# Reciprocal roots of layer norms: Newton steps on VectorE in place of GpSimd's power

**Profile.** The page is one execution under the profiler, slowest core; times in us unless marked ns, Lnnn a source line. Parts: engine busy times, 40 slices in busy tenths (PEclk is TensorE's granted clock), DMA queues, the critical chain, the costliest instruction groups (busy, mean ns, idle before and its releaser), DMA issues. The chain is left out here.

```text
span 1829.1 us, 20183 instructions
## 1 busy us (share of the span) xinstructions
PE 1541.3 (84%) x6412; PEld 1066.4 (58%) x6412; DVE 965.8 (53%) x2341; ACT 409.7 (22%) x978; POOL 791.3 (43%) x867
## 2 busy tenths in 40 slices
PE   3469776799999999999999667989799699798775
PEld 2466454577676677667655325667567466576342
DVE  5699786877876786786562313331422423423321
ACT  2300322232232132232110002123232232232201
POOL 3310375665653554455000007546564564665300
PEclk9589898899999999999989898989999999999885
DMA  6152598564565656557412239646464453554400
GB/s 208 26 186 78 176 333 264 139 188 126 142 183 158 197 153 190 160 164 181 119 48 86 76 110 389 221 120 194 119 183 137 138 167 104 166 159 140 82 12 12
DMA packets 107038, 275.99 MB, mean 151 GB/s; under 512 B 23406, under 2 KB 29611, under 8 KB 106708
## 3 DMA queue, kind: packets, MB, share of 16 engines
q0 software_dynamic: 60576, 194.55, 37.0%
q1 hardware_dynamic: 42559, 75.25, 12.2%
q10 hardware_dynamic: 3806, 5.01, 0.8%
HBM read 252.33 MB, written 22.41 MB: 150 GB/s over the span
## 5 line engine op out<-in xcount | busy, mean ns | idle before, releaser
L1708 POOL DMA_INDIRECT arena<-rel_rows,arena x352 | 346.2, 983 | 207.5 <-issue 80.7
L1927 PE MATMUL PSA<-arena,ROWS 128*128 128x256 f32 x1408 | 358.6, 406 | 83.4 <-issue 44.0
L1458 PE MATMUL PSA<-RES,ROWS 128*128 128x260 f32 x1268 | 325.9, 402 | 60.6 <-DVE RES L1239 58.9
L1927 PEld LDWEIGHTS PSA<-arena,ROWS 128*128 128x128 f32 x1408 | 275.2, 202 | 171.5 <-issue 105.2
L1218 POOL DMA_INDIRECT RES<-h_rows,arena x308 | 301.3, 978 | 148.5 <-PE PSA L1458 78.4
L1458 PEld LDWEIGHTS PSA<-RES,ROWS 128*128 128x128 f32 x1268 | 245.6, 199 | 129.1 <-issue 74.8
L1724 DVE TENSOR_SCALAR ROWS<-iota_f,arena 128x128 f32<-128x128 f32 x352 | 98.6, 300 | 276.2 <-PE PSA L1927 257.8
L1239 DVE TENSOR_TENSOR RES<-RES,PSA 128x520 f32<-128x520 f32 x317 | 217.2, 685 | 6.8 <-DMA RES<-h_rows,arena 6.7
L1876 ACT COPY X<-PSA 128x256 f32 x176 | 65.5, 372 | 447.9 <-PE PSA L1927 447.2
L1412 ACT COPY ACC<-PSA 128x260 f32 x176 | 66.0, 375 | 397.3 <-PE PSA L1458 392.0
L1057 POOL TENSOR_TENSOR sd<-mv,eps 128x2 f32<-128x2 f32 x45 | 8.7, 194 | 327.5 <-DVEq L1051 327.4
(11 more groups left out here) (362 smaller groups left out, 1662.0 us busy)
## 6 DMA issues: line engine op xcount, KB each, us to landing
ROWS<-in_L_gnn_rel_W SPq DMA_DIRECT2D x10, 1024.0 KB, 7.7
arena<-in_L_gnn_rel_W SPq DMA_DIRECT2D x10, 1024.0 KB, 7.7
rel_rows<-arena SPq DMA_DIRECT2D x40, 250.0 KB
arena<-qt SPq DMA_DIRECT2D x16, 585.0 KB
arena<-rel_rows,arena POOLq DMA_INDIRECT x352, 3.7
RES<-h_rows,arena POOLq DMA_INDIRECT x317, 3.8
arena<-in_L_ffn_W SPq DMA_DIRECT2D x16, 256.0 KB, 4.7
arena<-in_L_ffn_W SPq DMA_DIRECT2D x8, 512.0 KB, 9.3
```

The lines of the kernel that those rows point to most:

```text
L1458: ins = pe.matmul(PS[q][:, 0:AW // 2], OH[:, s % UNIT, :], G[s % SLOTS][:, q * (AW // 2):(q + 1) * (AW // 2)], start=False, stop=False, sk ...
L1708: pool.indirect_dma_start(G[:, s % SLOTS2, :], None, m.rel_rows, bass.IndirectOffsetOnAxis(ap=IDX1[:, s:s + 1], axis=0)).then_inc(m.g_ld[s ...
L1927: ins = pe.matmul(SUM[q], OH[:, s % UNIT, :], G[:, r, q * (D // 2):(q + 1) * (D // 2)], start=False, stop=False, skip_group_check=True)
```

**Old kernel.**

- median of 3 runs: 1825.99 us (1823.84 to 1831.11)
- profiled execution, its own time: 1830.88 us
- its span in the profile: 1829.1 us
- TensorE busy (matmuls): 1541.3 us, 84%
- VectorE busy: 965.8 us, 53%
- GpSimd busy: 791.3 us, 43%
- ScalarE busy: 409.7 us, 22%
- mean granted clock of TensorE: 0.92
- second layer's gathers (L1708): 352, 983 ns each; 0.30 us between two
- second layer's 16 matmuls of a unit (L1927), in the chain that ended last: 3.46 us
- idle TensorE before first-layer messages (L1458): 60.6 us, 58.9 of them for VectorE's L1239
- the add of epsilon and the power on GpSimd (L1057, L1059): 45 times 192 ns and 713 ns (medians)

**Reference program.**

```python
h_all = jnp.einsum('nd,rdf->nrf', x, rel_W) + rel_b
msg = h_all[src, edge_type]
agg = jax.ops.segment_sum(msg, dst, num_segments=n)
agg = agg / jnp.maximum(deg, 1.0)[:, None]
h = x @ self_W + self_b + agg
x1 = layer_norm(x + h, ln1_w, ln1_b)
f = jax.nn.gelu(x1 @ W1 + b1, approximate=False) @ W2 + b2
out = layer_norm(x1 + f, ln2_w, ln2_b)
# then x = x + out; layer_norm(x) feeds a small network whose output is added to x
```

**Patch.** Each set of statistics ends with an addition of epsilon on VectorE, in both layers; GpSimd no longer adds it. In the second layer (`newton=True`) VectorE then computes the reciprocal root itself: a first value by an integer shift and subtraction on the bits of the number, then three Newton steps of three operations each. GpSimd's call for the roots and the wait for it are gone there. In the first layer GpSimd still computes the power.

```diff
-    def __init__(self, m, tag, low, high, at):
+    def __init__(self, m, tag, low, high, at, newton=False):
+        self.newton = newton
@@ stats
         for j in range(GT):
             dve.bn_aggr(mv[:, j, :], st[:, j, :])
+        dve.drain()
+        _, mv, sd, rstd = self.views(g)
+        dve.tensor_scalar(sd, mv[:, :, 1], EPS, None, ALU.add)
         dve.drain().then_inc(self.var_ready, 1)
+        if self.newton:
+            part = st[:, 0, 0:GT]
+            dve.tensor_scalar(rstd.bitcast(I32), sd.bitcast(I32), 1, None, ALU.arith_shift_right)
+            dve.drain()
+            dve.tensor_scalar(rstd.bitcast(I32), rstd.bitcast(I32), -1.0, float(0x5F3759DF), ALU.mult, ALU.add)
+            dve.drain()
+            for _ in range(3):
+                dve.tensor_tensor(part, rstd, rstd, ALU.mult)
+                dve.drain()
+                dve.scalar_tensor_tensor(part, part, -0.5, sd, ALU.mult, ALU.mult)
+                dve.drain()
+                dve.scalar_tensor_tensor(rstd, part, 1.5, rstd, ALU.add, ALU.mult)
+                dve.drain()
@@ roots (GpSimd)
         pool.wait_ge(self.var_ready, self.count[g, k])
-        pool.tensor_tensor(sd, mv[:, :, 1], self.m.eps[:, 0:1].to_broadcast((P, GT)), ALU.add)
-        pool.drain()
         pool.tensor_tensor(rstd, sd, self.m.half[:, 0:GT], ALU.pow).then_inc(self.rstd_ready, 1)
@@ wait (VectorE)
-        dve.wait_ge(self.rstd_ready, self.count[g, k])
+        if not self.newton:
+            dve.wait_ge(self.rstd_ready, self.count[g, k])
@@ second_layer
-    norms = Norms(m, "g", 0, HIGH2, ROOTS2)
+    norms = Norms(m, "g", 0, HIGH2, ROOTS2, newton=True)
@@ second layer, GpSimd
-                    if k in ROOTS2:
-                        norms.roots(pool, g, k)
```

**Effect.** Run time went down by 1.4%.

| | before | after |
|---|---|---|
| median | 1827.14 us (1823.84 to 1831.11, 4 runs) | 1801.32 us (1799.46 to 1803.83, 4 runs) |
| ratio after / before | | 0.9859, 95% interval 0.9835 to 0.9883 |
| span of the profiled execution | 1829.1 us | 1799.4 us |

The change makes the kernel 25.8 us faster, 1.4%. The forecast was 1789 us, 37 us less; the time lies in the range, 1768 to 1812. The two profiled spans differ by 29.7 us.

What follows compares the result with a forecast made beforehand. The second layer was taken as held up at group borders, where VectorE waits for GpSimd's root and gathers stop. 1826 us, less 40 in the second layer, plus 3 in the first, gives 1789 us, range 1768 to 1812.

Steps and rivals of the forecast that it cites:

- Removed waits: Second layer, mostly at borders between node groups: VectorE's waits for GpSimd's root, 58.6 us over 15 roots, disappear.
- The price of Newton: Second layer, VectorE: eleven small drained operations per root plus the epsilon, 2.9 us each, 43 us over 15 roots.
- Free gathers: Second layer: gathers keep running, winning 9 us at each of four borders, 4 us at first root, 40 us total.
- strongest way to a slower kernel: Second layer: gathers never short, Newton before one-hot tiles; 43 us added, 30 back, first layer 3: 1842 us; slower 0.06.
- The tail: Behind the second layer's last gather: root and Newton cost the same, so nothing is won.
- The first layer: First layer: the epsilon adds 30 x 0.24 = 7 us to VectorE, on which TensorE partly waits; 3 us lost.

**Why the time came inside the range, and which steps of the forecast were wrong.**

The change replaced GpSimd's addition, drain and power by Newton steps on VectorE in the second layer, and in the first it moved the addition of epsilon and with it dropped the drain. It made the kernel 25.8 us faster (1827.14 to 1801.32 us). The forecast was 1789 us, range 1768 to 1812.

**Main cause: GpSimd's drain is gone.** With only the epsilon moved, so that the drain falls away in both layers and GpSimd still computes every root, the kernel took 1790.74 us, ratio 0.980. With one drain put back in front of each power it took 1830.1 us, ratio 1.001. So the drain was worth some 39 us, and the move of the root to VectorE won nothing over a bare power: the full change is about 11 us slower than the epsilon's move alone (ratios 0.9859 and 0.9798).

**Removed waits.** The forecast took VectorE's 58.6 us of waits for roots out of the second layer. They are gone. It did not ask what they consisted of: it read the 3.75 us between a 0.19 us addition and a 0.72 us power as part of a root on GpSimd. They were the drain's. Where GpSimd is free, a bare power gives the root 1.0 us after the start of the epsilon.

**The price of Newton.** Forecast 2.9 us per root from the spacing of small operations, measured 3.15 us, from 1276.22 to 1279.37 us. This step was good. Its place was seen too: the steps stand before the next one-hot tiles. TensorE then idles for 3.23 us behind such a root, and with two of three Newton steps left out the kernel came to 1785.47 us, 15 us less where 21 us of operations were left out.

**Free gathers.** The forecast gave 9 us to each border between two groups and 4 us to the first root, 40 us for the second layer in all, and let this hold the price of Newton. With Newton alone changed and the first layer left as before, the kernel took 1812.61 us, ratio 0.9916: 15 us. This is the step that failed by size. Its mechanism was right: TensorE's waits for gathered rows in the second layer, behind the first one, fell from 17.1 to 1.9 us, and with Newton on VectorE, and GpSimd stopping as before for a root that nobody needs, the kernel took 1833.24 us. So running gathers carry all of Newton's gain; of that stop 10 us come from waiting and the power (1810.75 us without the addition and the drain) and 18 us from the addition and the drain. But at a border the starvation of TensorE by late gathers and its idling behind Newton take turns. The first three borders shrank by 8.4 us together, from 192.6 to 184.2 us, where 27 us were forecast; TensorE's idle time in them went from 41.6 to 39.7 us. With the epsilon alone moved the same three took 170.8 us, with 25.8 us idle: 21.8 us shorter, near the 27. So the size that the forecast gave to free gathers was about what the missing drain gives, and three times 3.15 us of Newton at each border, in front of TensorE's one-hot tiles, took the larger part of it back. The last border shrank by 12.8 us. The first root's stretch shrank by 7.7 us, of which the trace of a kernel with a drain in front of every root shows 4.6 us as well, at the same clock of 0.96 as after the change (0.91 before).

The forecast's strongest way to a slower kernel was that gathers were never short and that each Newton root stands in front of TensorE's one-hot tiles: 1842 us. Its second half came true, its first did not.

**The tail.** Forecast: root and Newton cost the same there. The tail became 6.0 us longer. It has two roots, and in the quiet tail the old ones were cheap. These are GpSimd's rows before:

```profile
1775.61 0.19 POOL L1057 TENSOR_TENSOR sd<-mv,eps 128x2 f32<-128x2 f32 x1 [18.17 <-DVEq L1051]
1776.11 0.71 POOL L1059 TENSOR_TENSOR rstd<-sd,half 128x2 f32<-128x2 f32 x1 [0.31 <-issue]
```

With a gap of 0.31 us addition and power take 1.2 us, and Newton takes 3.15 us. TensorE's wait over these two roots went from 15.8 to 19.3 us. Another 3.3 us lie behind the start of the last output transfer: the program ends with a drain on GpSimd in both kernels, which took 0.21 us before and takes 3.49 us after.

**The first layer.** Forecast: 30 additions of 0.24 us on VectorE, a loss of 3 us. Measured, the change's part in the first layer is a gain of about 10 us (1812.61 us without it, 1801.32 us with it; ratios 0.9916 and 0.9859). The forecast looked at the added operation and not at the drain that went with it: 25 gaps in front of powers, 48.0 us before, are gone, and each power starts 0.11 to 0.12 us behind the epsilon. Yet one root gave nearly all of what the traces show. At the layer's first root GpSimd's gap was 10.55 us, VectorE waited for it and made no rows, and TensorE stood idle for 7.72 us; after the change it is 0.80 us at the same place. Before, then after:

```profile
302.92 0.72 POOL L1059 TENSOR_TENSOR rstd<-sd,half 128x2 f32<-128x2 f32 x1 [10.55 <-issue]
303.68 0.16 DVE L1250 SCALAR_TENSOR_TENSOR arena<-mv,rstd 128x2 f32<-128x2 f32 x1 [6.06 <-POOL rstd L1059]
307.72 6.18 PE L1458 MATMUL PSA<-RES,ROWS 128*128 128x260 f32 x16 [7.72 <-DVE RES L1239]
...
293.57 0.73 POOL L1074 TENSOR_TENSOR rstd<-sd,half 128x2 f32<-128x2 f32 x1
301.76 0.68 PE L1474 MATMUL PSA<-RES,ROWS 128*128 128x260 f32 x2 [0.80 <-DVE RES L1255]
```

By this matmul the kernel after the change is 6.0 us ahead, and at the first self product of the second layer (1126.14 us against 1132.88) it is 6.7 us ahead: the 37 us of shorter gaps behind it moved little. Over the whole layer VectorE's waits for roots fell from 11.4 to 2.5 us, its wait for gathered rows from 6.7 to 2.5 us, and TensorE's wait for VectorE's rows from 58.9 to 54.9 us.

**Why the range still held.** Two errors had opposite signs, and that was luck: the second layer gave about 15 us and not 40, the first gave about 10 and did not lose 3.

**What to carry to other kernels.**

A drain on GpSimd behind a stream of indirect DMAs can be dear: here 45 of them cost some 39 us. Move the operation that makes it necessary to the engine that has the data, and let the semaphore do the ordering. Before replacing an operation because its engine is slow, split its latency into the rows of its instructions and the gap between them: here 0.9 us were work and, at twelve of the second layer's fifteen roots, 2.4 to 6.2 us were a gap that the timeline puts down to no instruction; it was the drain's. A stream of small drained VectorE operations costs 0.24 us each and is dear exactly where the next tile of TensorE stands behind it: eleven of them lost to a 0.72 us power on GpSimd (1801.32 against 1790.74 us).

**What the runs showed of the hardware.**

The length of the gap that a GpSimd drain leaves follows the number of indirect DMAs (gathers, and stores of the output) that GpSimd has issued since its drain before (each layer ends with one). Read from the kernel before, counting them in the trace (the gap is the idle time between the addition and the power):

| indirect DMAs since then | time from the last one's issue to the addition us | gap us |
|---|---|---|
| 0 (six roots behind the first layer's gathers) | 45 and more | 0.13 to 0.15 |
| 4 | 7.0 | 0.47 |
| 8 (three roots) | 5.8 to 8.2 | 0.80 |
| 12 (three roots) | 7.4 to 10.5 | 1.12 to 1.13 |
| 26 | 8.3 | 2.27 |
| 46 (three roots) | 8.4 to 8.5 | 3.90 |
| 74 | 10.0 | 6.20 |

The line is 0.15 us and 0.082 us for each indirect DMA: (6.20 - 0.15) / 74 = 0.082, (3.90 - 0.15) / 46 = 0.082. Of the 45 roots 29 lie within 0.03 us of it; at all of these the last indirect DMA was issued at least 3.2 us before the addition. It is not elapsed time: one of the roots with a count of zero comes 90 us after the root before it, and its gap is 0.13 us. The kernel with Newton and GpSimd stopping for each root of the second layer agrees: 74 gathers behind the drain that ends its first layer, its gap is 6.19 us. The last row's root:

```profile
1214.24 0.19 POOL L1057 TENSOR_TENSOR sd<-mv,eps 128x2 f32<-128x2 f32 x1 [9.02 <-DVEq L1051]
1220.64 0.72 POOL L1059 TENSOR_TENSOR rstd<-sd,half 128x2 f32<-128x2 f32 x1 [6.20 <-issue]
```

Its gathers had landed long before (3.7 us from issue to landing in the median). At 13 roots the last gather was issued at most 2.7 us before the addition; there the gap is 0.5 to 3.5 us longer than the line, and the power starts 4.0 to 5.5 us after that gather's issue, near its landing. So the drain seems to wait for both: for outstanding transfers and for some 0.08 us of bookkeeping per transfer issued. That the second part is bookkeeping is argued, not shown; the line in the count is what the rows show. Three roots fit neither: the first, behind 91 indirect DMAs and with megabyte loads in flight (10.55 us, where the line gives 7.6 us), one behind 30 (2.80 us, 0.2 us above the line), and the last (0.45 us with a count of zero). Only the drain pays this: in the kernel with the epsilon alone moved, the first power of the second layer starts 0.11 us behind the epsilon's end.

The end of the program pays too. From the start of the last output transfer to the end of the span it is 6.4 to 6.5 us in the three kernels with drains in the second layer (1822.66 to 1829.1 us before) and 9.7 to 9.9 us in the five without (1789.72 to 1799.4 us after). The difference is the drain with which the program ends, 0.2 us in the three and 3.5 us in the five. The drain that ends the first layer grew in the same way where the others had gone, from 0.78 to 8.98 us, but nothing waited for it: the second layer's first gather comes some 49 us behind the last power in both. Before, then after, the ends of the program and of the first layer (ns: shortest, median, longest):

```profile
L1673 POOLq DRAIN  x1: 212/212/212, 1828.7 to 1828.7; - x1
L148 POOLq DRAIN  x1: 781/781/781, 1045.3 to 1045.3; - x1
...
L1689 POOLq DRAIN  x1: 3491/3491/3491, 1795.7 to 1795.7; - x1
L148 POOLq DRAIN  x1: 8985/8985/8985, 1039.6 to 1039.6; - x1
```

So a drain left out is in part paid by the next one. The line of the table does not hold for these two: they stand behind 362 and 385 indirect DMAs without a drain, for which it would give some 30 us each. Why they are shorter is open.

The 6.20 us in front of the first power of the second layer could be read otherwise. The Trainium skill, GPSIMD Engine Reference, Instruction dispatch, says that the first call of a freshly loaded kernel on GpSimd pays about 6 us of code loading with no visible instruction. The trace does not agree with that reading here: the gap is absent with the drain left out, it returns with the drain put back, and the later gaps follow the count.

The Trainium skill, GPSIMD Engine Reference, Instruction dispatch, also says that consecutive GpSimd instructions are no barrier between its cores and that a wait on the producer's semaphore is to be put between them. The order before used a drain for this; in the first layer after the change the ordering comes with the semaphore that VectorE increments. No run here tried such a wait between two GpSimd instructions.

The Trainium skill, DMA: Bandwidth & Descriptors, SWDGE vs HWDGE vs iDMA, says that for DMAs issued from GpSimd its cores compute the descriptors in software and append them to rings. No run here shows whether that is the work that the drain settles.
